# GAT messages on Trainium2: source rows weighed per head before Wl, loaded four times over

### What is the reference?

```python
xl = (x @ Wl + bl).reshape(n, H, C)
xr = (x @ Wr + br).reshape(n, H, C)
e = leaky_relu(xl[src] + xr[dst], 0.2)
logits = einsum('ehc,hc->eh', e, att)
alpha = softmax of logits over the edges of one dst, per head
out = segment_sum(xl[src] * alpha[:, :, None], dst, num_segments=n)
return out.mean(axis=1) + bias
```

### What does the change do?

The projection and its copies go. The values of a chunk are loaded four times, once to each 32 partitions, so that all partitions hold x[src] beside the four heads' weights of a half. The products weigh x[src] itself, and the products that add up heads take Wl/8 (32 features of each of four heads on the partitions) in place of the constant averaging matrix. The four banks of the projection go to the ring of the spread products (three to seven), and GpSimd takes tiles 1, 4 and 6 in place of 2 and 6.

```diff
-    RING = 3
+    RING = 7
...
-        xs = [sb(f"values{k}", [128, G, W]) for k in range(DEEP)]
+        xr = [sb(f"values{k}", [128, Q, FW]) for k in range(DEEP)]
+        wm = sb("wl_mean", [128, 2, D])
-        y = [sb(f"y{t}", [128, FW]) for t in range(2 * Q)]
-        ps_y = [ps(f"y{q}", [128, FW]) for q in range(Q)]
-        NP = 2
+        POOLS = (1, 4, 6)
+        NP = len(POOLS)
...
             def load(c):
                 k = c % DEEP
-                after(sp, s["y_made"], (c - DEEP + 1) * NT)
-                sp.dma_start(xs[k][:, :, :].rearrange("p g w -> p (g w)"), g.values[c]).then_inc(s[f"values_loaded{k}"], 16)
+                after(sp, s["weighted"], (c - DEEP + 1) * NV)
+                after(sp, s["weighted_pool"], (c - DEEP + 1) * NP)
+                for h in range(4):
+                    sp.dma_start(xr[k][32 * h:32 * h + 32, :, :], g.values[c].rearrange("(q f) e -> f q e", f=D)).then_inc(s[f"values_loaded{k}"], 16)
...
+            for h in range(4):
+                sp.dma_start(wm[32 * h:32 * h + 32, :, :], m.a.Wl[layer].rearrange("d (t h f) -> h d t f", t=2, h=4)[h]).then_inc(s["w_loaded"], 16)
             load(0)
...
-            def project(c, half):
-                if half == 0:
-                    pe.wait_ge(s[f"values_loaded{c % DEEP}"], 16 * (c // DEEP + 1))
-                for q in range(Q):
-                    after(pe, s["y_copied"], (2 * c + half - 1) * Q + q + 1)
-                    pe.matmul(ps_y[q][:, :], wl[32 * q:32 * q + 32, 128 * half:128 * half + 128],
-                              xs[c % DEEP][32 * q:32 * q + 32, :, :], start=True, stop=True).then_inc(s["y_made"], 1)
...
             def add_heads(c, half):
+                if c == 0 and half == 0:
+                    pe.wait_ge(s["w_ready"], 1)
...
-                    last = pe.matmul(ps_m[32 * q:32 * q + 32, :, :], g.mean[:, :], wx[t][:, :], start=(half == 0), stop=(half == 1))
+                    last = pe.matmul(ps_m[32 * q:32 * q + 32, :, :], wm[:, half, :], wx[t][:, :], start=(half == 0), stop=(half == 1))
...
-            project(0, 0)
             for c in range(C):
                 for t in range(NT):
                     spread(c, t)
                     if t == 1 and c >= 1:
                         add_heads(c - 1, 1)
-                    if t == 2:
-                        project(c, 1)
-                    if t == 5 and c + 1 < C:
-                        project(c + 1, 0)
...
             def weigh(c, t):
                 dve.wait_ge(s["spread"], c * NT + t + 1)
-                dve.wait_ge(s["y_copied"], c * NT + t + 1)
+                dve.wait_ge(s[f"values_loaded{c % DEEP}"], 64 * (c // DEEP + 1))
                 after(dve, s["heads_added"], 2 * (c - 1) + t // Q + 1)
-                dve.tensor_tensor(wx[t][:, :], slot(c, t)[:, :], y[t][:, :], ALU.mult).then_inc(s["weighted"], 1)
+                dve.tensor_tensor(wx[t][:, :], slot(c, t)[:, :], xr[c % DEEP][:, t % Q, :], ALU.mult).then_inc(s["weighted"], 1)
...
+            dve.wait_ge(s["w_loaded"], 64)
+            dve.tensor_scalar(wm[:, :, :], wm[:, :, :], 1.0 / H, None, ALU.mult).then_inc(s["w_ready"], 1)
             for p in range(2):
                 rest(p)
...
-            def take_y(c, t):
-                act.wait_ge(s["y_made"], c * NT + t + 1)
-                wait_weighted(act, c - 1, t)
-                act.activation(y[t][:, :], ps_y[t % Q][:, :], ACT.Copy).then_inc(s["y_copied"], 1)
...
-                take_spread(c, 2)
-                for t in range(4, NT):
-                    take_y(c, t)
-                take_spread(c, 6)
-                if c + 1 < C:
-                    for t in range(4):
-                        take_y(c + 1, t)
+                for t in POOLS:
+                    take_spread(c, t)
                 take_own(c)
...
-                for x, t in enumerate((2, 6)):
+                for x, t in enumerate(POOLS):
                     pool.wait_ge(s["spread_copied"], NP * c + x + 1)
-                    pool.wait_ge(s["y_copied"], c * NT + t + 1)
-                    after(pool, s["heads_added"], 2 * (c - 1) + x + 1)
-                    pool.tensor_tensor(wx[t][:, :], wide[x][:, :], y[t][:, :], ALU.mult).then_inc(s["weighted_pool"], 1)
+                    pool.wait_ge(s[f"values_loaded{c % DEEP}"], 64 * (c // DEEP + 1))
+                    after(pool, s["heads_added"], 2 * (c - 1) + t // Q + 1)
+                    pool.tensor_tensor(wx[t][:, :], wide[x][:, :], xr[c % DEEP][:, t % Q, :], ALU.mult).then_inc(s["weighted_pool"], 1)
```

More of the change, by code:

```diff
@@ L1644, in gat_messages_step @@
         s = st.sems("state_zeroed", *[f"values_loaded{k}" for k in range(DEEP)], "shifted", "alpha_made",
-                    "first_made", "rest_made", "second_made", "third_made", "parts_moved0", "parts_moved1", "y_made", "y_copied",
+                    "first_made", "rest_made", "second_made", "third_made", "parts_moved0", "parts_moved1", "w_loaded", "w_ready",
                     "spread", "spread_copied", "own_turned", "own_copied", "weighted", "weighted_pool", "heads_added", "scanned", "sums_turned", "sums_copied",
                     "sums_stored0", "sums_stored1")
-        xs = [sb(f"values{k}", [128, G, W]) for k in range(DEEP)]
+        xr = [sb(f"values{k}", [128, Q, FW]) for k in range(DEEP)]
+        wm = sb("wl_mean", [128, 2, D])
         parts = [sb(f"parts{k}", [128, 3, PW], BF16) for k in range(2)]
         al = [sb(f"spread{k}", [3 * Q * H, G, PW], BF16) for k in range(2)]
-        y = [sb(f"y{t}", [128, FW]) for t in range(2 * Q)]
         wx = [sb(f"weighted{t}", [128, FW]) for t in range(2 * Q)]
@@ L1654, in gat_messages_step @@
         ob = [sb(f"ob{k}", [128, R, DS]) for k in range(2)]
-        wl = g.wl
-        ps_y = [ps(f"y{q}", [128, FW]) for q in range(Q)]
         ps_a = [ps(f"a{k}", [128, FW]) for k in range(RING)]
@@ L1666, in on_pool @@
         def on_pool(t):
-            return t in (2, 6)
+            return t in POOLS
         def by_vector(c, t):
-            return c * NV + t + 1 - (t >= 2) - (t >= 6)
+            return c * NV + t + 1 - sum(t >= p for p in POOLS)
         def by_pool(c, t):
-            return c * NP + (t >= 2) + (t >= 6)
+            return c * NP + sum(t >= p for p in POOLS)
         def slot(c, x):
@@ L1877, in take_spread @@
                 after(act, s["weighted_pool"], by_pool(c, t) - NP)
-                act.activation(wide[(t >= 6)][:, :], slot(c, t)[:, :], ACT.Copy).then_inc(s["spread_copied"], 1)
+                act.activation(wide[POOLS.index(t)][:, :], slot(c, t)[:, :], ACT.Copy).then_inc(s["spread_copied"], 1)
             def take_own(c):
@@ L1893, in _ @@
                 second(p)
-            for t in range(4):
-                take_y(0, t)
             for c in range(C):
```

### What does the profiler show before the change?

The page is one execution under the profiler, slowest core; times in us unless marked ns, Lnnn a source line. Parts: engine busy times, 40 slices in busy tenths (PEclk is TensorE's granted clock), DMA queues, the critical chain, the costliest instruction groups (busy, mean ns, idle before and its releaser), DMA issues. The chain is left out here.

```text
span 5360.1 us, 76348 instructions
## 1 busy us (share of the span) xinstructions
PE 4171.3 (78%) x28496; PEld 2011.4 (38%) x28496; DVE 2873.8 (54%) x5736; ACT 1308.3 (24%) x2338; POOL 3023.7 (56%) x3001
## 2 busy tenths in 40 slices
PE   4597278869678859769868848999959699598795
PEld 3233134423344423344432233333334344344343
DVE  7353445556435556535456527888835355254453
ACT  0022024356324346414336501111100000000000
POOL 7776077722357722347742237766267677476674
PEclk9798589979779979869889958999979799699896
DMA  4242134412124412114322212222123243133331
GB/s 139 58 101 66 18 68 72 71 38 80 36 53 72 72 39 76 54 37 77 67 41 75 63 26 47 46 49 46 28 66 98 58 100 91 46 94 80 83 97 36
DMA packets 686215, 343.48 MB, mean 64 GB/s; under 512 B 517349, under 2 KB 609612, under 8 KB 684316
## 3 DMA queue, kind: packets, MB, share of 16 engines
q1 hardware_dynamic: 592594, 288.74, 21.3%
q0 software_dynamic: 90208, 47.12, 6.9%
q10 hardware_dynamic: 3050, 2.81, 0.2%
HBM read 225.28 MB, written 105.43 MB: 62 GB/s over the span
## 5 line engine op out<-in xcount | busy, mean ns | idle before, releaser
L2743 PE MATMUL tag_hop_ps_p<-tag_hop_mask,tag_pick_table 125*128 125x512 bf16 x4368 | 982.5, 381 | 149.7 <-DVE tag_hop_mask L2682 149.7
L2659 POOL DMA_INDIRECT tag_hop_rows<-node_table,src_ids x832 | 858.6, 1032 | 361.3 <-issue 262.5
L1250 POOL DMA_INDIRECT gat_scores_rows<-node_table,src_ids x912 | 867.9, 952 | 298.0 <-issue 276.7
L2743 PEld LDWEIGHTS tag_hop_ps_p<-tag_hop_mask,tag_pick_table 125*128 125x128 bf16 x4368 | 424.5, 98 | 669.6 <-issue 200.9
L1921 POOL TENSOR_TENSOR gat_messages_weighted<-gat_messages_wide,gat_messages_y 128x512 f32<-128x512 f32 x156 | 198.2, 1271 | 719.8 <-ACT gat_messages_wide L1878 719.8
L2266 POOL DMA_INDIRECT equi_edges_rows<-node_table,src_ids x416 | 409.8, 985 | 181.7 <-issue 123.4
L1267 ACT ACTIVATE gat_scores_bent<-gat_scores_ps_u,gat_bsum 128x512 f32<-128x512 f32 x624 | 378.0, 688 | 424.6 <-PE gat_scores_ps_u L1352 424.6
L1825 DVE TENSOR_TENSOR gat_messages_weighted<-gat_messages_ps_a,gat_messages_y 128x512 f32<-128x512 f32 x468 | 310.4, 684 | 253.4 <-PE gat_messages_ps_a L1764 246.2
L2464 DVE TENSOR_TENSOR equi_edges_prod<-equi_edges_ps_g,equi_edges_hidden 128x1024 f32<-128x1024 f32 x312 | 366.0, 1215 | 113.1 <-PE equi_edges_ps_g L2380 109.5
L2789 ACT ACTIVATE tag_hop_ob<-tag_hop_ps_s 128x512 f32<-128x512 f32 x104 | 62.1, 597 | 1219.6 <-PE tag_hop_ps_s L2768 1219.6
L1339 PE MATMUL gat_scores_ps_p<-gat_scores_mask,gat_scores_table 125*128 125x512 bf16 x1512 | 357.1, 385 | 0.0
(11 more groups left out here) (535 smaller groups left out, 6483.6 us busy)
## 6 DMA issues: line engine op xcount, KB each, us to landing
tag_hop_plc<-place_natural SPq DMA_DIRECT2D x52, 512.0 KB
sums_dram<-tag_hop_ob SPq DMA_DIRECT2D x104, 256.0 KB
tag_hop_grp<-group_natural SPq DMA_DIRECT2D x52, 500.0 KB
gat_sums<-gat_messages_ob SPq DMA_DIRECT2D x78, 320.0 KB
gat_scores_starts<-starts_dram SPq DMA_DIRECT2D x78, 256.0 KB
gat_values<-gat_scores_xs SPq DMA_DIRECT2D x78, 256.0 KB
gat_messages_values<-gat_values SPq DMA_DIRECT2D x78, 256.0 KB
gat_scores_rows<-node_table,src_ids POOLq DMA_INDIRECT x912
```

The lines of the kernel that those rows point to most:

```text
L1250: pool.indirect_dma_start(rows[x % DEEP][:, r, :], None, m.table, bass.IndirectOffsetOnAxis(ap=m.src[:, c * T + r:c * T + r + 1], axis=0))\
L2659: pool.indirect_dma_start(rows[i % 2][:, r, :], None, m.table, bass.IndirectOffsetOnAxis(ap=m.src[:, 2 * i * T + r:2 * i * T + r + 1], axi ...
L2743: last = pe.matmul(ps_p[:, q, :], table[:, v, b * 128:(b + 1) * 128], mask[b][:, q, :], start=(b == 0 and v == 0), stop=(b == G1 - 1 and v ...
```

### How fast was the old version?

| | us |
|---|---|
| time, median of 3 (range) | 5358.48 (5355.75 to 5362.2) |
| profiled execution, own time | 5361.84 |
| its span in the trace | 5360.1 |
| TensorE busy in the span | 4171.3 (78%) |
| VectorE busy | 2873.8 (54%) |
| ScalarE busy | 1308.3 (24%) |
| GpSimd busy | 3023.7 (56%) |
| mean of one message product on GpSimd | 1.271 |
| mean of one spread product on TensorE | 0.390 |

### What was predicted before the run?

TensorE with its three banks was taken to bound the kernel before, a loop through the bank of sums after: (9.17 - 7.2) x 78 = 154 us saved, 3 us added for starts, 5358 - 154 + 3 = 5207 us, range 5130 to 5285.

### Did it help?

Change in run time: -3.1%.

| | before | after |
|---|---|---|
| time, median of 4 (range), us | 5357.11 (5355.28 to 5362.2) | 5190.71 (5186.75 to 5193.64) |
| profiled execution, us | 5361.84 | 5193.64 |
| span in the trace, us | 5360.1 | 5191.9 |

The ratio is 0.9689, with a 95% interval of 0.9677 to 0.9701: 166 us less. The forecast was 5207 us, in a range of 5130 to 5285.

What follows compares the result with a forecast made beforehand.

Steps and rivals of the forecast that it cites:

- TensorE with its three banks sets the pace before: Message stages before the change: TensorE, busy 8.47 of 9.17 us per chunk, and the three banks it hands round set the pace.
- Seven banks do not free the chunk down to VectorE's 5 us; a loop through the one bank of sums holds it: Message chunk after: ps_m sums must complete before the scan, and the scan before the next chunk's sums, despite VectorE's 5.0 us.
- A third product on GpSimd does not limit: Message chunk after: GpSimd's three products take 3 x 1.27 = 3.8 us, not limiting; VectorE keeps five products and the scan.
- The loop takes 7.2 us: Message chunk after: scan 1.59, head sums 1.07, transposes 0.6 to 0.9, spreads 1.2, head sums 1.07, two products 1.37: 7.2 us.
- The starts cost 3 us: Start of each layer: the weights' own load and the fourfold first load delay it about 1 us, 3 us together.
- Transfers suffice: Message chunk's loads and stores: 1.38 MB in 7.2 us ask 191 GB/s; enough if loads to 32 partitions spread as well.

### Why was the prediction right, and which of its terms were not?

The main cause: the kernel is 166 us faster because TensorE's stream no longer sets the pace of the message stages: it was busy 8.47 of 9.17 us in a chunk and is now busy 4.59 of 6.40. The chunk's period at full clock fell from 9.17 to 6.40 us over 78 chunks. A ladder of runs prices the parts at full clock. With ScalarE's copies and the old loads out but TensorE's sixteen projection passes kept, a chunk takes 8.10 us (kernel 5283 us). Without the passes it takes 6.92 (5263 us). With four more banks for the spread products it takes 6.01 (5148 us). With tiles 1, 4 and 6 on GpSimd in place of 2 and 6, which is the whole change, it takes 6.40 (5191 us).

Point by point:

- *TensorE with its three banks sets the pace before.* Right in the main. Passes and banks are worth 1.18 and 0.91 us of a chunk. ScalarE's copies, which the forecast did not name as a limit, are worth 1.07 together with the new loads, which share their step.
- *Seven banks do not free the chunk down to VectorE's 5 us; a loop through the one bank of sums holds it.* Right, and shown. Issuing the second half's head sums two spread products later, with no work changed, brought the chunk to 5.46 us and the kernel to 5135 us. The forecast for that edit was a chunk of 5.7 and 5140 us; that the time came so close is partly luck, as the clock's loss mostly went too and waits for stores came in its place.
- *A third product on GpSimd does not limit.* GpSimd itself does not: it waits 463.3 us in all, for ScalarE's copies. But the split is not free: with tiles 2 and 6 there and seven banks the chunk took 6.01 us and the kernel 5148 us, 43 less than the whole change. Some 30 of these are the 0.39 us a chunk, the rest fits the clock, which stayed at 1.00 over most of each stage in that run. A third product as such need not cost: with three there and the second head sums issued later the chunk took 5.46. That points at which tiles VectorE can finish before those sums.
- *The loop takes 7.2 us.* Mis-sized: 6.40. The sum put full latencies end to end. Three spread products were taken as 1.2 us, but back to back two of them took 0.52 and the third reached VectorE 0.43 us after its start. The transposes were taken as 0.9 and took 0.60, two products took 1.21, not 1.37, and each set of head sums 1.00, not 1.07. The gain at full clock was therefore (9.17 - 6.40) x 78 = 216 us and not 154.
- *The clock stays.* This was not said, but every duration of the sum was taken from a chunk at a clock of 1.00, and here the prediction missed a term. In the new loop TensorE is busy 4.59 of 6.40 us and waits about 1.8 for each scan. Its granted clock then falls to the lower level, 1.2 GHz, for part of some chunks; seven per stage take about 8.0 us, and 21 x 1.6 = 34 us go. With six useless products in that wait the clock stayed at 1.00 but for one chunk, and the kernel took 5160 us, 31 less although it did more; some 22 of these lie in the chunks, 10 at the stages' starts. The Trainium skill, page "TensorE: Matmul & The Clock Gate", section "A second HAM failure mode: psum-queue depth-cycling", describes a clock that swings between half and full where TensorE idles briefly between groups of matmuls; the trace agrees, with 0.78 in a slow chunk and head sums of 1.93 us in place of 1.06.
- *The starts cost 3 us.* Mis-sized: about 15. With one load per chunk the kernel took 5169 us, so 21 us hang on the fourfold loads; about 5 of these are three slow chunks less, which the 34 us above hold already. The move of the second piece of the weights stands behind eight loads of 256 KB, and the second scan comes 10.8 to 11.7 us after the first; with one load it came after 6.39. Against chunks of 6.40 that is 14.6 us over the three stages. The Trainium skill, page "DMA: Bandwidth & Descriptors", section "Two DMAs through the same engine are not ordered", says that descriptors of one queue on one engine start in order. The trace agrees: the spread products waited 3.26 us for moves issued behind the loads.
- *Transfers suffice.* Right for this loop: the chunk takes 6.40 us at full clock with four loads and with one. The queue reached more than the 191 GB/s that the forecast asked of it: in a stretch of 26 us it moved 211, and 252 with the second head sums issued later. But the fourfold loads delay the stores of sums, and ScalarE waits for them to land: 47.0 us in all with the change and 141.7 with the later head sums, never before the change and never with one load. In a shorter loop that shows: with the later head sums chunks of up to 9.1 us stand among those of 5.46.

So the 5207 us came close because the errors balance: 62 us too little for the loop, against 34 for the clock and some 12 for the starts that were not counted. 5207 - 62 + 34 + 12 is 5191, as measured; the terms are rounded, so the last few microseconds mean nothing.

Open: with TensorE kept busy one or two long chunks per stage remain. Ahead of each, ScalarE waited 3.5 to 4.8 us for a store of sums and TensorE then 1.0 to 1.5 us for ScalarE, but no run took that wait away with the clock held up. A third product on GpSimd with another choice of tiles was not tried either.

### What carries over to other kernels?

When a change takes work off the engine that sets the pace, follow the next loop by starts in the timeline, not by adding the durations of its members: pipelined products follow each other faster than each one lasts. Then ask what the relieved engine does with its new idle time: for TensorE it can lower the clock of the work that is left, and then a run with useless products in the wait tells what that costs. Price each part of a bundled change alone: here one part, the other choice of tiles for GpSimd, cost 43 of the microseconds that the others had won.

### What did the runs show of the hardware?

- Four loads to 32 partitions each use more of the DMA engines' time per byte than one load to 128: 90.9% at 211 GB/s (105.8% at 252 with the second head sums issued later), against 32% at 100 GB/s with one load. In the second stage a 2 KB packet of the loads took 145 ns in mean, against 101 with one load; the packets of the stores changed little (127 against 122). Whether it is the 32 partitions or the same rows read four times was not tried apart.
- Sixteen passes taken off TensorE were worth 1.18 us a chunk at full clock, 92 us over 78 chunks, and the time fell by 20 us only (5283 to 5263 us): 42 longer chunks, 67 us in all, gave most of the rest back. In one of them the granted clock was 0.80; with the passes it was 0.99 over each stage.
- The granted clock fell with a chunk of 6.40 us in which TensorE was busy 4.59, and stayed at 1.00 over most of each stage with one of 6.01 in which it was busy 4.60.
